# Expert weights gathered in 2 MB pieces, and rows added to y in two scatters per block with three buffers

## What was changed

An s_wi piece is 2 MB (four chunks of 128 rows) in place of 1 MB, and the first half of s_wo is one piece of 2 MB in place of two: 5 + 4 weight gathers per block in place of 10 + 4. The metadata row has four entries: token, weight, and the token once more in the third column if this is the pair with the token's lower expert, else in the fourth; the other column holds a number out of bounds, and so do both for unused slots. Each block makes two scatters to y, by the third and by the fourth column. The first kind waits for no scatter; the second waits for the first kind of the block before. Unused slots are skipped in both, and from the fourth block on in the gather of x. Three buffers hold y rows, at another place. Ahead of the stage the first expert's s_wi loads are three pieces of 2 MB early, and a fourth behind the metadata scatter of the sixth token tile; before they were six of 1 MB early, one ahead of that scatter and one behind it.

```diff
-NW = 10
+NW = 5
+NMT = 4
+NYB = 3
     def piece(c):
-        if c < 8:
-            return s_wi[:, c * 2 * C:(c + 1) * 2 * C]
+        if c < 4:
+            return s_wi[:, c * 4 * C:(c + 1) * 4 * C]
...
         def load_first(c):
-            src = d_wffn[c * P:(c + 1) * P, :] if c < NW else d_wo32[(c - NW) * P:(c - NW + 1) * P, :]
-            po.dma_start(out=piece(c), in_=src).then_inc(d_w[c], 16)
+            if c < NW:
+                for hf in range(2):
+                    cs = slice(hf * 2 * C, (hf + 1) * 2 * C)
+                    po.dma_start(out=piece(c)[:, cs], in_=d_wffn[c * P:(c + 1) * P, cs]).then_inc(d_w[c], 16)
+            else:
+                po.dma_start(out=piece(c), in_=d_wo32[(c - NW) * P:(c - NW + 1) * P, :]).then_inc(d_w[c], 16)
...
-        for c in range(6):
+        for c in range(3):
             load_first(c)
...
+        scatter_meta(NT - 3)
         po.wait_ge(d_x1o[2], 32)
-        po.wait_ge(a_ln, NTT + 6)
-        load_first(6)
-        scatter_meta(NT - 3)
         po.wait_ge(d_x1o[0], 48)
         po.wait_ge(a_ln, NTT + 7)
-        load_first(7)
+        load_first(3)
         scatter_meta(NT - 2)
         scatter_meta(NT - 1)
...
-            po.indirect_dma_start(s_xg[:, (b % 3) * C:(b % 3 + 1) * C], None, d_xn, tokens(b)).then_inc(d_xg[b % 3], 16)
+            po.indirect_dma_start(s_xg[:, (b % 3) * C:(b % 3 + 1) * C], None, d_xn, tokens(b),
+                                  bounds_check=last_tok if b >= 3 else last_x, oob_is_err=False).then_inc(d_xg[b % 3], 16)
...
-        def scatter_y(b):
-            po.wait_ge(a_y, 2 * (b + 1))
-            po.wait_ge(v_y, 2 * (b + 1))
-            if b >= 1:
-                po.wait_ge(d_sc, 16 * b)
-            po.indirect_dma_start(d_y, tokens(b), s_yb[:, (b % 2) * C:(b % 2 + 1) * C], None,
-                                  compute_op=ALU.add).then_inc(d_sc, 16)
+        def scatter_y(b, second):
+            if second:
+                if b >= 1:
+                    po.wait_ge(d_sc[0][(b - 1) % NYB], 16 * ((b - 1) // NYB + 1))
+            else:
+                po.wait_ge(a_y, 2 * (b + 1))
+                po.wait_ge(v_y, 2 * (b + 1))
+            po.indirect_dma_start(d_y, tokens(b, 2 + second), s_yb[:, (b % NYB) * C:(b % NYB + 1) * C], None,
+                                  compute_op=ALU.add, bounds_check=last_tok, oob_is_err=False).then_inc(d_sc[second][b % NYB], 16)
...
             if b + 1 < NB:
-                for c in range(8):
-                    po.wait_ge(p_f1, 8 * b + c + 1)
+                for c in range(4):
+                    po.wait_ge(p_f1, 8 * b + 2 * c + 2)
                     gather_w(b + 1, c)
             if b >= 1:
-                for c in range(8, NW):
-                    po.wait_ge(p_f2, 8 * (b - 1) + 2 * (c - 7))
-                    gather_w(b, c)
+                po.wait_ge(p_f2, 8 * (b - 1) + 4)
+                gather_w(b, 4)
                 for i in range(NW2):
                     po.wait_ge(p_f2, 8 * (b - 1) + 5 + i)
                     gather_w2(b, i)
-                scatter_y(b - 1)
-        scatter_y(NB - 1)
+                scatter_y(b - 1, 0)
+                scatter_y(b - 1, 1)
+        scatter_y(NB - 1, 0)
+        scatter_y(NB - 1, 1)
...
             for ch in range(NCH):
-                c = ch // 2
-                if ch % 2 == 0:
-                    te.wait_ge(d_w[c], 16 * (b + 1))
+                if ch % 4 == 0:
+                    te.wait_ge(d_w[ch // 4], wcount(b, ch // 4))
```

More of the change, by code:

```diff
@@ L28 @@
 NB = 23
-NW = 10
+NW = 5
 NW2 = 4
-NCONV = (NE - 1) * NW
+NCONV = (NE - 1) * NW * 2
 BIG = 20000
+NMT = 4
+NYB = 3
 NCR = 8 + 8 + 64 + 64 + NB + NB + 1 + 1 + 1 + NW
@@ L52, in build_program @@
     d_wg = dram("wg_im", [P, NCH * NE], F32, "ExternalInput")
-    d_wffn = dram("wffn_im", [NE * NW * P, 2 * C], F32, "ExternalInput")
+    d_wffn = dram("wffn_im", [NE * NW * P, 4 * C], F32, "ExternalInput")
     d_sq = dram("c_sq", [P, 4 * P], BF16, "ExternalInput")
@@ L59, in build_program @@
     d_zero = dram("c_zero", [P, C], F32, "ExternalInput")
-    d_minit = dram("c_minit", [NE * KB + NB * P, 2], F32, "ExternalInput")
+    d_minit = dram("c_minit", [NE * KB + NB * P, NMT], F32, "ExternalInput")
     d_y = dram("y", [KB + P, C], F32, "ExternalOutput")
     d_xn = dram("xnd", [KB + P, C], BF16, "Internal")
-    d_meta = dram("metad", [NE * KB + NB * P, 2], F32, "Internal")
-    d_wb = dram("wbd", [NCONV * P, 2 * C], BF16, "Internal")
+    d_meta = dram("metad", [NE * KB + NB * P, NMT], F32, "Internal")
+    d_wb = dram("wbd", [(NE - 1) * NW * P, 4 * C], BF16, "Internal")
     d_aT = dram("aTd", [NPAIR, P, 2 * KB], BF16, "Internal")
@@ L152, in build_program @@
     s_posf = nxr("s_posf", [P, 2], F32)
-    s_meta = nxr("s_meta", [P, 2 * 4], F32)
+    s_meta = nxr("s_meta", [P, 2 * 2 * NMT], F32)
+    s_sec = nxr("s_sec", [P, 1], F32)
+    s_tok = nxr("s_tok", [P, 2], F32)
     s_carry = nxr("s_carry", [P, NE], F32)
@@ L164, in build_program @@
     s_inT = at("s_inT", [P, 2 * KB], BF16, 60 * KiB)
-    s_yb = at("s_yb", [P, 2 * C], F32, 64 * KiB)
+    s_yb = at("s_yb", [P, NYB * C], F32, 160 * KiB)
     s_wi = at("s_wi", [P, 8 * 2 * C], BF16, 96 * KiB)
@@ L182, in build_program @@
     s_widx2 = nxr("s_widx2", [P, NB * NW2], U32)
-    s_mt = nxr("s_mt", [P, NB * 2], F32)
+    s_mt = nxr("s_mt", [P, NB * NMT], F32)
     assert r <= 92 * KiB, r
@@ L203, in piece, with wcount @@
     def piece(c):
-        if c < 8:
-            return s_wi[:, c * 2 * C:(c + 1) * 2 * C]
+        if c < 4:
+            return s_wi[:, c * 4 * C:(c + 1) * 4 * C]
         if c < NW:
-            return s_wo[:, (c - 8) * 2 * C:(c - 7) * 2 * C]
-        return s_wo[:, (c - 6) * C:(c - 5) * C]
+            return s_wo[:, 0:4 * C]
+        return s_wo[:, (c - 1) * C:c * C]
+    def wcount(b, c):
+        return 16 * (b + 2) if c < NW else 16 * (b + 1)
     c_ident = s_sq[:, 0:P]
@@ L233, in build_program @@
     d_init, d_initp, d_rtl, d_cv, d_ms = sem("d_init"), sem("d_initp"), sem("d_rtl"), semn("d_cv"), semn("d_ms")
-    d_mt, d_xg, d_w, d_sc = semn("d_mt", 4), semn("d_xg", 3), semn("d_w", NW + NW2), sem("d_sc")
+    d_mt, d_xg, d_w, d_sc = semn("d_mt", 4), semn("d_xg", 3), semn("d_w", NW + NW2), [semn("d_s" + k, NYB) for k in "ab"]
     a_neg, a_con, a_dec, a_qrow, a_std, a_ln, a_te = (sem(n) for n in ("a_neg", "a_con", "a_dec", "a_qrow", "a_std", "a_ln", "a_te"))
@@ L386, in convert @@
                 po.wait_ge(d_cv[i % 2], 16 * (i // 2))
-            po.dma_start(out=d_wb[i * P:(i + 1) * P, :], in_=d_wffn[(NW + i) * P:(NW + i + 1) * P, :]).then_inc(d_cv[i % 2], 16)
+            g, cs = i // 2, slice(i % 2 * 2 * C, (i % 2 + 1) * 2 * C)
+            po.dma_start(out=d_wb[g * P:(g + 1) * P, cs], in_=d_wffn[(NW + g) * P:(NW + g + 1) * P, cs]).then_inc(d_cv[i % 2], 16)
         load_wkv(0)
@@ L417, in scatter_meta @@
                     d_meta, bass.IndirectOffsetOnAxis(ap=s_pos[:, 2 * par + k:2 * par + k + 1], axis=0),
-                    s_meta[:, 4 * par + 2 * k:4 * par + 2 * k + 2], None).then_inc(d_ms[par], 16)
+                    s_meta[:, NMT * (2 * par + k):NMT * (2 * par + k + 1)], None).then_inc(d_ms[par], 16)
         def add_bout(tt):
@@ L443, in gather_meta, with tokens @@
         def gather_meta(b):
-            po.indirect_dma_start(s_mt[:, 2 * b:2 * b + 2], None, d_meta,
+            po.indirect_dma_start(s_mt[:, NMT * b:NMT * (b + 1)], None, d_meta,
                                   bass.IndirectOffsetOnAxis(ap=s_midx[:, b:b + 1], axis=0)).then_inc(d_mt[b % 4], 16)
-        def tokens(b):
-            return bass.IndirectOffsetOnAxis(ap=s_mt[:].bitcast(U32)[:, 2 * b:2 * b + 1], axis=0)
+        def tokens(b, col=0):
+            return bass.IndirectOffsetOnAxis(ap=s_mt[:].bitcast(U32)[:, NMT * b + col:NMT * b + col + 1], axis=0)
         def gather_x(b):
@@ L464, in gather_w @@
                                   bounds_check=last_row, oob_is_err=False).then_inc(d_w[c], 16)
-        def scatter_y(b):
-            po.wait_ge(a_y, 2 * (b + 1))
-            po.wait_ge(v_y, 2 * (b + 1))
-            if b >= 1:
-                po.wait_ge(d_sc, 16 * b)
-            po.indirect_dma_start(d_y, tokens(b), s_yb[:, (b % 2) * C:(b % 2 + 1) * C], None,
-                                  compute_op=ALU.add).then_inc(d_sc, 16)
+        def scatter_y(b, second):
[7 more added lines that the diff above has]
+                                  compute_op=ALU.add, bounds_check=last_tok, oob_is_err=False).then_inc(d_sc[second][b % NYB], 16)
+        last_tok, last_x = po.to_reg(KB - 1), po.to_reg(KB + P - 1)
         po.wait_ge(v_midx, 1)
@@ L483, in pool_program @@
         po.wait_ge(p_op, 2 * NT)
-        for c in range(8, NW + NW2):
+        for c in range(4, NW + NW2):
             load_first(c)
-        last_row = po.to_reg(NCONV * P - 1)
+        last_row = po.to_reg((NE - 1) * NW * P - 1)
         last_row2 = po.to_reg(NE * NW2 * P - 1)
@@ L509, in pool_program @@
                     gather_w2(b, i)
```

(50 more changed lines are left out.)

## What the kernel has to compute

```python
x = x + attn(layernorm(x), Wqkv, bqkv, Wout, bout, slopes)
xf = layernorm(x).reshape(-1, 2048)
top_logits, top_idx = top_k(xf @ w_gate, 2)
weights = softmax(top_logits)
# tokens sorted by expert; each token is in the groups of two experts
h0 = ragged_dot(sorted_x, wi_0, group_sizes)
h1 = ragged_dot(sorted_x, wi_1, group_sizes)
out_sorted = ragged_dot(silu(h0) * h1, wo, group_sizes)
x = x + (the two rows of out_sorted of each token, weighted and added)
```

## Where the time went without the edit

| | |
|---|---|
| time, median of 3 runs | 2042.59 us (2039.12 to 2053.78) |
| the profiled execution: its time / its span | 2048.11 us / 2046.5 us (slowest core, core 6) |
| spans of the eight cores | 1997.6 to 2046.5 us |
| PE busy | 1777.5 us (87%) |
| POOL (GpSimd) busy | 503.0 us (25%) |
| DVE / ACT busy | 565.9 / 483.4 us |
| queue of GpSimd's DMAs | 244.50 MB, 69.4% of 16 engines' span |
| chain that ended last | PE 60%, DMA 17%, s_wi gathers 7% |

### Profiler output for the unedited kernel

The page is one execution under the profiler, slowest core; times in us unless marked ns, Lnnn a source line. Parts: engine busy times, 40 slices in busy tenths (PEclk is TensorE's granted clock), DMA queues, the critical chain, the costliest instruction groups (busy, mean ns, idle before and its releaser), DMA issues.

```text
span 2046.3 us, 27610 instructions; the slowest of 8 cores (1997.6 to 2046.5 us)
## 1 busy us (share of the span) xinstructions
PE 1777.5 (87%) x9672; PEld 858.5 (42%) x9672; DVE 565.9 (28%) x1202; ACT 483.4 (24%) x975; POOL 503.0 (25%) x530
## 2 busy tenths in 40 slices
PE   2788899999999999999999979815998868897996
PEld 1444444544445445444454434302443423443442
DVE  2766422322223223232232325530111101110111
ACT  3666421222212222222222213310111101110111
POOL 0000000000000000000001033314666656565663
PEclk9889999999999999999999989957999989998999
DMA  9688589899898998989928297977877899889733
GB/s 205 185 208 225 132 134 112 115 128 110 133 107 115 127 111 136 107 107 135 104 61 152 63 222 146 122 90 143 244 208 178 245 263 258 191 266 265 148 52 62
DMA packets 75971, 312.81 MB, mean 153 GB/s; under 512 B 37584, under 2 KB 38096, under 8 KB 51040
## 3 DMA queue, kind: packets, MB, share of 16 engines
q0 software_dynamic: 63392, 244.50, 69.4%
q1 hardware_dynamic: 12448, 66.56, 12.9%
HBM read 625.47 MB, written 115.45 MB: 362 GB/s over the span
## 4 chain that ended last, share of the span: by engine, by line
PE 60%; DMA 17%; another core or an unknown queue 8%; issue 5%; DVE 5%; ACT 3%; POOL 1%; DVEq 0%; SPq 0%; ACTq 0%; POOLq 0%
PE pb L998 39%; DMA s_wi<-wbd,s_widx 7%; PE pb L1084 5%; PE pb L1206 5%; PE pb L1223 4%; PE pb L1100 3%; DMA s_xi<-xp 3%; DMA metad<-s_meta,s_pos 2%; DVE s_stat L697 2%; DMA y<-s_yb,s_mt 1%; ACT s_xh L543 1%; DMA s_xi<-xs 1%; DMA s_xr<-xs 1%; PE pb L1009 1%
## 5 line engine op out<-in xcount | busy, mean ns | idle before, releaser
L998 PE MATMUL pb<-s_wkv,s_xT 128*128 128x512 bf16 x4096 | 923.9, 382 | 0.0
L998 PEld LDWEIGHTS pb<-s_wkv,s_xT 128*128 128x128 bf16 x4096 | 393.3, 98 | 433.1 <-issue 11.9
L1206 PE MATMUL pb<-s_wi,s_xgT 128*128 128x512 bf16 x1472 | 342.8, 392 | 58.6 <-DMA s_wi<-wbd,s_widx 43.0
L730 DVE TENSOR_TENSOR s_kv<-pb,s_bkv 128x512 bf16<-128x512 f32 x256 | 176.8, 691 | 610.1 <-PE pb L1009 382.3
L1206 PEld LDWEIGHTS pb<-s_wi,s_xgT 128*128 128x128 bf16 x1472 | 145.4, 100 | 252.3 <-issue 97.1
L560 ACT ACTIVATE s_kp<-s_kv,s_rs 128x128 bf16<-128x128 bf16 x248 | 99.6, 402 | 538.3 <-DVE s_kv L730 538.1
L462 POOL DMA_INDIRECT s_wi<-wbd,s_widx x176 | 174.5, 992 | 146.0 <-PE pb L1206 71.7
L387 POOL DMA_DIRECT2D wbd<-wffn_im x70 | 34.6, 495 | 695.0 <-DMA wbd<-wffn_im 525.0
L1223 PE MATMUL pb<-s_wo,s_inT 128*128 128x512 bf16 x736 | 174.6, 391 | 14.7 <-DVE s_yb L952 10.6
L938 DVE TENSOR_TENSOR s_inter<-s_silu,pb 128x512 bf16<-128x512 bf16 x46 | 29.5, 683 | 420.3 <-ACT s_silu L659 386.6
L1084 PE MATMUL pb<-s_xT,s_wq 128*128 128x512 bf16 x512 | 116.9, 383 | 2.7 <-DMA s_wq<-wq_im 2.7
(11 more groups left out here) (119 smaller groups left out, 1123.0 us busy)
## 6 DMA issues: line engine op xcount, KB each, us to landing
wbd<-wffn_im POOLq DMA_DIRECT2D x70, 1024.0 KB, 18.7
s_xi<-xp SPq DMA_DIRECT2D x24, 1024.0 KB, 8.7
s_wkv<-wkv_im POOLq DMA_DIRECT2D x16, 1024.0 KB, 13.1
s_wq<-wq_im POOLq DMA_DIRECT2D x8, 1024.0 KB, 9.2
s_xi<-xs SPq DMA_DIRECT2D x8, 1024.0 KB, 8.2
s_wo<-wout POOLq DMA_DIRECT2D x16, 512.0 KB, 6.0
s_xr<-xs SPq DMA_DIRECT2D x8, 1024.0 KB, 8.4
s_wi<-wffn_im POOLq DMA_DIRECT2D x8, 1024.0 KB
```

What stands on the lines that cost most here:

```text
L730: ve.tensor_tensor(kvsl(s, 0, 512), pbank(s % 2), s_bkv[:], ALU.add).then_inc(v_kv, 1)
L998: mm = te.matmul(pbank(s % 2), s_xT[:, t * C + ch * P:t * C + (ch + 1) * P], s_wkv[:, w0:w0 + 512], start=(ch == 0), stop=(ch == NCH - 1))
L1206: mm = te.matmul(pbank(i), lhs, s_wi[:, ch * C + i * 512:ch * C + (i + 1) * 512], start=(ch == 0), stop=(ch == NCH - 1))
```

## On the chip

The edit saved 3.0% of the run time.

| | before | after |
|---|---|---|
| time, median of 10 runs | 2043.43 us | 1984.36 us |
| ratio, 95% interval | | 0.9696 [0.9666, 0.9727] |
| the profiled execution: its time / its span | 2048.11 / 2046.5 us (core 6) | 1982.33 / 1980.7 us (core 3) |
| POOL busy | 503.0 us | 434.6 us |
| first matmul on s_wi, median of eight cores | 1404.3 us | 1365.7 us |

The kernel is 3.0% faster, some 60 us, about twice the 27 us forecast.

A forecast was written before the change was run, and what follows sets the result against it. Behind attention the chain alternates between TensorE and weight gathers, with DMA engines setting the arrival of new experts' weights. Terms 5 + 10 + 5 + 14 + 8 - 15 = 27 us of 2042.6 gave 2015 us, between 1980 and 2042.

The forecast's parts named there:

- the order of the scatters: Ahead of the expert stage: a 41.03 us metadata scatter is issued before a weight load, not behind it; 8 us gain counted.
- routing: Ahead of the expert stage: routing gets a few small VectorE operations; 1 us cost.
- the term ahead of the stage: Metadata scatter held the chain behind a weight load; issuing it first gains 8 us, with the last two scatters queued longer.
- the dropped traffic: Expert changes: unused slots skipped, 30% of y and x traffic goes; 2 us at each of seven changes, 14 us gain.
- 5 at the end: End of the kernel: the last scatter waits 9.76 us for the one before; two independent ones save about 5 us.
- y buffers: Second product's 15.0 us of waits for evicted y, from buffers a scatter still holds; three buffers gain 10 us.
- coarser releases: Expert changes: 2 MB pieces are freed and used in 16-matmul steps; about 2 us at each of seven, 14 us cost.
- fewer issues: GpSimd's busy time per block falls from 17.5 to 14.1 us, mostly hidden behind TensorE; 5 us gain.

## Looking back

### Why the prediction had the direction right and the size wrong

The prediction, 27 us of gain (2015 us), put 20 us of it into the stage of the experts and 7 ahead of it (8 for the order of the scatters, less 1 for routing). Measured were some 60 us (1984.36 against 2043.43 us, ratio 0.9696 [0.9666, 0.9727]), of which some 39 lie ahead of the stage (median of the cores). That 1984 us still falls into the stated 1980 to 2042 is luck: most of the gain has a cause that the prediction did not name.

**The main cause: the metadata rows got wider, and so lie further apart in DRAM.** The change needed two more columns, so the rows that each token scatters to the table in DRAM went from 8 to 16 B. That alone, with nothing else of the change, moved the first matmul of the expert stage from 1404.3 to 1362.6 us (median of the cores) and the time by a ratio of 0.980 [0.971, 0.989], some 40 us. With 8 B rows packed side by side, the 1 MB stores of the residual that run beside the scatters took 20.1 us to land on core 3; with 16 B rows 10.3 us; with 8 B rows placed 64 B apart 4.1 us, and that kernel too gained (0.979 [0.969, 0.989], start 1357.2 us). Rows of 8 B side by side in a table of twice the length cured nothing (19.4 us, start 1401.0 us). So neither writes of 8 B as such nor the place of the table does it, but how close together the scattered rows lie. The runs show the spacing and not what happens in the memory between neighbouring rows; and since no run wrote 8 B at a distance of 16 B, the share that the greater width of the rows has in it is not shown.

The Trainium skill (DMA: Bandwidth & Descriptors, Specifications) says that transfers below 512 B are done as a read-modify-write. No run here shows the read-modify-write itself. The rows of all these tables lie below 512 B, and those of 8 B far apart disturb the stores least (4.1 us): size alone does not set the price here.

**The step that failed** is the term ahead of the stage. The prediction read a metadata scatter of 41 us in the chain as a queue behind a weight load, and so counted 8 us for its new order. The load was not the main wait: with the old rows and the scatter issued ahead of the load, it still held the chain of core 3 for 30.8 us (39.9 before), and with the old order and rows 64 B apart the same scatters, issued 15 us behind the load, landed there in 4 to 5 us. With the old rows the new order is worth 6 to 10 us: larger gathers with the new load order started the stage at 1394.5 us, against 1401.0 and 1404.3 in the two profiles with rows of 8 B side by side and the old order. With rows of 16 B it is worth nothing that shows: the start is 1362.6 us with the old order and those rows alone, 1365.7 with the whole change. In place of 8 us, 39 were gained there, by the spacing of the rows. The prediction's rows began at 1380 us, and what lies ahead of it went unread: three stores of 1 MB to y stood in the chain of core 3 with 23.5, 16.8 and 28.9 us, and one glance at the loads of the same size (6.6 us) would have asked what held them. That the rows had doubled in width stood in the diff and was put at nothing.

**Skipped slots and the tail: about the right size, by another way at the end.** Forecast were 14 us for the dropped traffic and 5 at the end. With 16 B rows and skipped slots alone, the stage took 586 us on cores 0 to 3, against 607 before: about 21 us, of which 8 lie at the end (from the last matmul to the end 12 to 14 us before, 4.5 there), where the last blocks' scatters now move nothing. The two independent scatters, meant for that end, were not needed for it.

**y buffers: a wait of one core read as a wait of the kernel.** The 15.0 us that TensorE waited for evicted y stood on core 6. On core 3 it waited 3.2 us before and 3.3 us after: there the forecast 10 us were not to be had. On core 6 the wait did fall, to 3.4 us, but on that core the blocks without a change of expert got shorter too, and no run changed the buffers alone.

**Larger gathers: a cost alone, nothing in the whole change.** Forecast were 14 us of cost by coarser releases and 5 us of gain by fewer issues, 9 us of cost together. Alone on the kernel before, they made the stage of cores 0 to 3 longer by 16 us (623 against 607); how much of it is cost and how much gain the run does not tell apart. In the whole change 1 MB gathers and 2 MB gathers gave the same stage on the cores that could be compared (597 and 599 us). With 1 MB gathers and two scatters GpSimd needed 24.0 us for a block, and with 2 MB gathers fewer issues; that this pays back the coarser pieces is likely and not shown, as TensorE's blocks without a change of expert kept their 22.2 us. The Trainium skill (DMA: Bandwidth & Descriptors, Bandwidth) advises batches of 1 MiB and more; the gathers before had that size already, and doubling it brought no shorter stage here.

**The sum, on cores 0 to 3.** Start 39 us earlier, stage 10 us shorter (skipped slots 21, given back in half by the rest of the change; as the whole change with 1 MB gathers had 597 us too, on the other die, this points to the second scatter and the third buffer, and no run shows it): 49 us, from a mean span of 2008.8 to 1959.5 us. So rows of 16 B and skipped slots alone, at a ratio of 0.973 [0.962, 0.983], come as far as the whole change within the noise. The time is that of the slowest core, and that was on the other die before, where blocks without a change of expert took 22 to 29 us in place of 22 and the stage 637 us. After the change those cores take 599 us. Why that die's blocks stretch is open. It goes with the size of the gathers: in 25 of the 26 executions with 1 MB gathers that are compared here, the cores of one die took on average 12 to 41 us longer than the other's, with granted clocks within 0.01 of each other; in the twelve with 2 MB gathers it was 0 to 16 us. In the profiles, that of the changed kernel with 1 MB gathers left aside, the first silu of a block begins up to 3.6 to 8.7 us after the recorded end of its first product on each core of the longer die where the gathers are of 1 MB, and at most 2.1 us after it on all other cores. How much of the slowest core's time the larger gathers saved in this way is not shown: with rows of 16 B and skipped slots the time was 1982.20 us in spite of 1 MB gathers.

### What to carry to other kernels

When many small rows are scattered to DRAM, give them room: rows of 8 B set 64 B apart cost nothing that showed (expert stage 609 us on cores 0 to 3, against 607) and freed the plain stores beside them, which landed in 4.1 us in place of 20.1. When a plain store takes several times as long as a load of its size, ask what runs beside it before sizing anything else; and check a wait on a core of each die before counting it as the kernel's.

### What the hardware showed that was not expected

- A few thousand bytes of 8 B rows, scattered side by side and not 64 B apart, slowed 1 MB stores from 4.1 to 20.1 us, while the queue that carried the rows was busy for 0.3% of the 16 engines' time (core 3, 1240 to 1300 us).
- In the stretched blocks of one die, other engines see TensorE's results later than its records end. With rows of 16 B alone, core 3 (start us, length us, instruction), the second product's matmuls in TensorE's record, which come behind the first product's:

```profile
1431.68 3.74 PE L1228 MATMUL pb<-s_wo,s_inT 128*128 128x512 bf16 x16
```

and ScalarE's silu, which waits for the first product alone:

```profile
1434.53 1.08 ACT L660 ACTIVATE s_silu<-pb 128x512 bf16<-128x512 f32 x2 [15.71 <-remote]
```

By the record the first product had ended near 1431.8 us; silu began 2.7 us later, and the granted clock of that stretch is given as 1.00, the level of 2.4 GHz. On core 5 in the same run the two lie within 0.3 us. A busy TensorE in the records is then no proof of its pace; the distance between the silus of successive blocks is.
